# Eight gathered bags paced and summed by the DMA, and a reordered head, in a recommendation forward pass on 8 cores

### What does this kernel compute?

```python
x = _mlp(dense_x, bot, sigmoid_last=False)            # 13 -> 512 -> 256 -> 64
pooled = jax.vmap(lambda tab, ix: jnp.take(tab, ix, axis=0).sum(axis=1))(tables, indices)   # 26 tables of 12500 x 64
Tcat = jnp.concatenate([x[:, None, :], jnp.transpose(pooled, (1, 0, 2))], axis=1)
Z = jnp.einsum('bim,bjm->bij', Tcat, Tcat)
li, lj = jnp.tril_indices(27, k=-1)
R = jnp.concatenate([x, Z[:, li, lj]], axis=1)
return _mlp(R, top, sigmoid_last=True)                # 415 -> 512 -> 256 -> 1
```

### What was edited?

It does several things together.

- Gathers: the bags are summed in periods 2 to 21 in even steps (before: 1, 2 and then to 21), and the first gather too waits for a count of unpacked units, which is reached at the start of period 0. Of a bag's 20 indirect DMAs the first 4 write four buffers and the other 16 add to them in the DMA (`ALU.add`), each once the DMA before it on the same buffer has landed; VectorE reduces 4 rows in place of 20.
- Loads: the row numbers of the first two tables are a transfer of their own. Chunks of tables 0 and 1 are issued so that about two are under way. The seven loads of the bottom MLP are two, the four small ones of the top MLP are one.
- Zeros: GpSimd no longer clears `slots` and `newest` (128x4096 and 128x2048 elements); it clears one bank's width, and two DMAs copy it there.
- Head: the bottom layers all run between the count units, from unit 1 on; `sum_abs` of table 0 goes with every second unit; most of `sum_abs` of table 1 moves into period 0; the first split of table 0 stands before the one-hots of table 1; the second table's steps have later slots. The dense vector is copied to its slot at the end of period 0.

```diff
-HEAD_BAGS = 2
+SUMS = 4
+FIRST_BAG = 2
...
-    if n < HEAD_BAGS:
-        return n + 1
-    return HEAD_BAGS + (C - HEAD_BAGS - 1) * (n - HEAD_BAGS + 1) // (bags - HEAD_BAGS)
+    return FIRST_BAG + (C - 1 - FIRST_BAG) * n // (bags - 1)
...
+    BOT_WEIGHTS = K1 * NBOT[2] + K2 * D
+    BOT_COLS = BOT_WEIGHTS + K1 + K2 + 1
+    TOP_COLS = M2 + M1 + M2 + 1
+    dense_w_bot0 = inp("dense_w_bot0", [NBOT[0], B + NBOT[1]])
+    bottom_rest = inp("bottom_rest", [P, BOT_COLS])
+    top_small = inp("top_small", [P, TOP_COLS])
+    first_idx = inp("first_idx", [P, EARLY_TABLES * PG], I32)
+    count_idx = inp("count_idx", [P, (C - EARLY_TABLES) * PG], I32)
...
-        rows = sb(ctx, "rows", [P, RING, L, D])
+        rows = sb(ctx, "rows", [P, RING, SUMS, D])
...
-        BOT_FIRST = UNITS - K1 - 2
+        BOT_FIRST = 1
...
+        second_hi_slot = {5: 0, 6: 1, 8: 2}
+        second_lo_slot = {5: 0, 7: 1}
...
+        first_abs_slot = {0: (1, 1), 1: (1, 2), 2: (1, 3), 3: (2, 0), 4: (2, 1), 5: (2, 2), 6: (2, 3)}
...
-        early_slot = {ROWMAX_SLOT: 0, SPREAD_SLOT: 1, TOP_SLOT: 2, EXP_SLOT: 2, SCALE_SLOT: 3}
+        early_slot = {ROWMAX_SLOT: 3, SPREAD_SLOT: 4, TOP_SLOT: 5, EXP_SLOT: 5, SCALE_SLOT: 5}
...
-                sp.dma_start(idx[:, :], count_idx).then_inc(idx_in, 16)
+                sp.dma_start(idx[:, 0:EARLY_TABLES * PG], first_idx).then_inc(first_idx_in, 16)
+                load_chunk(0, 0)
+                load_chunk(0, 1)
+                for dst, src in bot_loads:
+                    sp.dma_start(dst, src).then_inc(bot_in, 16)
+                sp.wait_ge(chunk_loaded[0][0], 16)
+                sp.dma_start(idx[:, EARLY_TABLES * PG:], count_idx).then_inc(idx_in, 16)
+                load_chunk(0, 2)
+                sp.wait_ge(chunk_loaded[0][1], 16)
+                load_chunk(0, 3)
+                for q in range(NP):
+                    sp.wait_ge(chunk_loaded[q // 2][2 + q if q < 2 else q - 2], 16)
+                    load_chunk(1, q)
                 sp.dma_start(look[:, :, :], look_idx).then_inc(look_in, 16)
+                sp.dma_start(top_cols[:, :], top_small).then_inc(top_in, 16)
                 for q in range(NP):
-                    load_chunk(0, q)
+                    load_chunk(2, q)
                     if q == 1:
-                        with nc.allow_non_contiguous_dma(reason="small biases"):
-                            for dst, src in bot_loads:
-                                sp.dma_start(dst, src).then_inc(bot_in, 16)
-                for q in range(NP):
-                    load_chunk(1, q)
-                with nc.allow_non_contiguous_dma(reason="small biases"):
-                    for dst, src in small_top_loads:
-                        sp.dma_start(dst, src).then_inc(top_in, 16)
-                for t in range(2, C):
+                        for whole in (slots[:, :, :].rearrange("p s k -> p (s k)"),
+                                      newest[:, :, :, :, :].rearrange("p h s k i -> p (h s k i)")):
+                            pieces_of = whole.rearrange("p (a x) -> p a x", x=BANK)
+                            sp.wait_ge(zeros_made, 1)
+                            sp.dma_start(pieces_of, zeros[:, :].rearrange("p (a x) -> p a x", a=1).to_broadcast(
+                                [P, pieces_of.shape[1], BANK])).then_inc(slots_zeroed, 16)
+                for t in range(3, C):
                     for q in range(NP):
                         load_chunk(t, q)
...
+                    first = PERIOD_OF[n - 1] if n > 0 else 0
+                    periods = PERIOD_OF[n] - first
                     if n >= RING:
                         pool.wait_ge(bag_summed, n - RING + 1)
                         pool.sem_inc(pool_waited, 1)
                     for l in range(L):
-                        if n >= HEAD_BAGS and l % PACE == 0:
-                            first, periods = PERIOD_OF[n - 1], PERIOD_OF[n] - PERIOD_OF[n - 1]
+                        landed = gathered[n % RING][l % SUMS]
+                        if l % PACE == 0:
                             pool.wait_ge(unpacked, UNITS * (first + 1) + UNITS * periods * l // L + 1)
                             pool.sem_inc(pool_waited, 1)
+                        if l >= SUMS:
+                            pool.wait_ge(landed, 16 * (L // SUMS * (n // RING) + l // SUMS))
+                            pool.sem_inc(pool_waited, 1)
                         nc.gpsimd.indirect_dma_start(
-                            rows[:, n % RING, l, :], None, tables[n // TILES],
+                            rows[:, n % RING, l % SUMS, :], None, tables[n // TILES],
                             bass.IndirectOffsetOnAxis(ap=look[:, n, l:l + 1].bitcast(U32), axis=0),
-                            compute_op=ALU.bypass).then_inc(gathered[n % RING], 16)
+                            compute_op=ALU.bypass if l < SUMS else ALU.add).then_inc(landed, 16)
...
-                nc.gpsimd.memset(slots[:, :, :], 0.0).then_inc(slots_zeroed, 1)
-                nc.gpsimd.memset(newest[:, :, :, :, :], 0.0).then_inc(slots_zeroed, 1)
+                nc.gpsimd.memset(zeros[:, :], 0.0).then_inc(zeros_made, 1)
...
+                        if stage == 0:
+                            pe.wait_ge(dense_kept, 1)
...
-                    if 0 <= u - BOT_FIRST < K1:
+                    if 0 <= u - BOT_FIRST < len(bot_steps):
                         bottom(u - BOT_FIRST)
                 spread_max(0)
-                for i in range(K1, len(bot_steps)):
-                    bottom(i)
...
-                        act.wait_ge(slots_zeroed, 2)
-                        for h in range(TILES):
-                            nc.scalar.activation(slots[h * D:(h + 1) * D, :, 0],
-                                                 bot_banks[i % 2][0:D, h * P:(h + 1) * P], ACT.Relu, bias=bb2[:, :])
                         nc.scalar.activation(feats[0:D, 0, :], bot_banks[i % 2][0:D, 0:B], ACT.Relu,
-                                             bias=bb2[:, :]).then_inc(bot_act, 1)
+                                             bias=bb2).then_inc(bot_act, 1)
+                def slot_dense():
+                    act.wait_ge(slots_zeroed, 32)
+                    act.wait_ge(bot_act, len(bot_steps))
+                    for h in range(TILES):
+                        last = nc.scalar.copy(slots[h * D:(h + 1) * D, :, 0], feats[0:D, 0, h * P:(h + 1) * P])
+                    last.then_inc(dense_kept, 1)
+                sum_abs(0, 0)
                 for u in range(UNITS):
                     unpack_unit(0, u)
-                    if u < NP:
-                        sum_abs(0, u)
-                    if 0 <= u - BOT_FIRST < K1:
+                    if u % 2 == 0 and u // 2 + 1 < NP:
+                        sum_abs(0, u // 2 + 1)
+                    if 0 <= u - BOT_FIRST < len(bot_steps):
                         bottom_relu(u - BOT_FIRST)
-                for i in range(NP):
-                    if i < HI_BEFORE and i in HI_ON_ACT:
-                        make_hi(0, i)
-                    if K1 + i < len(bot_steps):
-                        bottom_relu(K1 + i)
-                    if i > 0:
-                        sum_abs(1, i - 1)
+                for q in range(HI_BEFORE):
+                    if q in HI_ON_ACT:
+                        make_hi(0, q)
+                sum_abs(1, 0)
                 for t in range(C):
                     for u in range(UNITS):
                         if t + 1 < C:
                             unpack_unit(t + 1, u)
                         if hi_slot.get(u + UNITS) in HI_ON_ACT:
                             make_hi(t, hi_slot[u + UNITS])
-                        if t + 1 < C and hi_slot.get(u) in HI_ON_ACT:
-                            make_hi(t + 1, hi_slot[u])
-                        if t == 0 and u == 0:
-                            sum_abs(1, NP - 1)
-                        if t + 2 < C and u in abs_slot:
+                        if t + 1 < C and (hi_slot if t > 0 else second_hi_slot).get(u) in HI_ON_ACT:
+                            make_hi(t + 1, (hi_slot if t > 0 else second_hi_slot)[u])
+                        if t == 0 and u in first_abs_slot:
+                            sum_abs(*first_abs_slot[u])
+                        if t > 0 and t + 2 < C and u in abs_slot:
                             sum_abs(t + 2, abs_slot[u])
+                        if t == 0 and u == UNITS - 1:
+                            slot_dense()
...
-                    dve.wait_ge(gathered[n % RING], 16 * L * (n // RING + 1))
+                    for a in range(SUMS):
+                        dve.wait_ge(gathered[n % RING][a], 16 * (L // SUMS) * (n // RING + 1))
...
-                for d in range(PAIRS):
+                for d in range(PAIRS - 1):
                     onehot_pair(0, d)
+                place_lookups(1, range(EARLY_TABLES, C))
+                onehot_pair(0, PAIRS - 1)
                 dve.wait_ge(consts_ready, CONSTS)
+                weight_columns(1)
```

(84 more changed lines are left out.)

### What does the profiler show before the change?

How to read it: one execution, slowest core, us unless ns; L and a number is a source line. 1 busy time by engine, 2 the same in 40 slices (tenths; PEclk the granted TensorE clock), 3 DMA queues, 4 the chain that set the end, 5 groups by cost and what they waited for, 6 DMA issues and landing times.

```text
span 556.1 us, 11779 instructions; the slowest of 8 cores (511.2 to 556.1 us)
## 1 busy us (share of the span) xinstructions
PE 428.7 (77%) x4604; PEld 328.0 (59%) x4604; DVE 467.0 (84%) x672; ACT 410.3 (74%) x611; POOL 227.2 (41%) x176
## 2 busy tenths in 40 slices
PE   0401067969699978897799969899879898889897
PEld 0200044746488756785587746687658676557795
DVE  6510067999999999999999999999999999999623
ACT  0701068976689996899899996899998899786035
POOL 8777200003445452435734543654444442444000
PEclk9999997998799998999899998899999999899999
DMA  8921006445355455455465455455455445424000
GB/s 231 318 56 28 12 17 217 134 166 174 118 201 160 159 167 174 145 191 176 131 191 178 143 180 176 143 179 177 144 179 181 161 153 181 153 90 166 21 1 0
DMA packets 19566, 80.23 MB, mean 144 GB/s; under 512 B 4893, under 2 KB 5163, under 8 KB 19384
## 3 DMA queue, kind: packets, MB, share of 16 engines
q1 hardware_dynamic: 14392, 74.23, 40.0%
q0 software_dynamic: 5120, 5.25, 4.2%
HBM read 79.46 MB, written 0.00 MB: 143 GB/s over the span
## 4 chain that ended last, share of the span: by engine, by line
DVE 43%; issue 24%; PE 20%; another core or an unknown queue 7%; ACT 6%; DVEq 0%; ACTq 0%
DVE parts L858 11%; PE ps L484 11%; DVE parts L849 9%; DVE onehot_p L811 8%; DVE onehot_c L819 8%; ACT absolute L641 3%; PE ps L470 3%; DVE newest L870 3%; ACT counts L632 1%; PE ps L543 1%; PE ps L523 1%; DVE feats L365 1%; PE ps L497 1%; PE ps L566 1%
## 5 line engine op out<-in xcount | busy, mean ns | idle before, releaser
L421 POOL DMA_INDIRECT rows<-table,look x160 | 218.6, 1366 | 284.9 <-ACT counts L632 252.9
L632 ACT CAST counts<-ps 128x990 int32<-128x990 f32 (+1 forms) x198 | 220.1, 1136 | 103.3 <-PE ps L470 51.5
L484 PE MATMUL ps<-counts,parts 128*128 128x256 fp8e3 x2156 | 292.6, 285 | 0.0
L484 PEld LDWEIGHTS ps<-counts,parts 128*128 128x128 f16 x2156 | 200.4, 99 | 53.4 <-issue 0.2
L470 PE MATMUL ps<-onehot_c,onehot_p 60*128 60x99 bf16 x1892 | 82.8, 215 | 74.5 <-issue 39.2
L470 PEld LDWEIGHTS ps<-onehot_c,onehot_p 60*128 60x128 bf16 x1892 | 51.7, 98 | 110.8 <-issue 63.0
L811 DVE TENSOR_TENSOR onehot_p<-iota_by_lane,place 128x1280 bf16<-128x1280 bf16 (+1 forms) x110 | 81.3, 739 | 4.0 <-remote 3.3
L858 DVE SCALAR_TENSOR_TENSOR parts<-raw_last,coef,parts 128x1792 f16<-128x1792 f32 (+1 forms) x44 | 81.2, 1848 | 0.4
L858 DVE SCALAR_TENSOR_TENSOR parts<-raw_first,coef,parts 128x1792 f16<-128x1792 f32 (+1 forms) x44 | 81.2, 1845 | 0.4
L641 ACT ACTIVATE absolute<-raw_first 128x1792 bf16<-128x1792 f32 (+1 forms) x44 | 66.7, 1515 | 0.7 <-ACT absolute L641 0.4
L641 ACT ACTIVATE absolute<-raw_last 128x1792 bf16<-128x1792 f32 (+1 forms) x44 | 66.6, 1514 | 0.6 <-issue 0.2
(11 more groups left out here) (59 smaller groups left out, 194.3 us busy)
## 6 DMA issues: line engine op xcount, KB each, us to landing
raw_first<-counted SPq DMA_DIRECT2D x33, 896.0 KB
raw_last<-counted SPq DMA_DIRECT2D x33, 896.0 KB
raw_first<-counted SPq DMA_DIRECT2D x11, 448.0 KB
raw_last<-counted SPq DMA_DIRECT2D x11, 448.0 KB
rows<-table,look POOLq DMA_INDIRECT x160
wt<-w_top SPq DMA_DIRECT2D x1, 1792.0 KB
wb<-w_bot SPq DMA_DIRECT2D x1, 512.0 KB
wt<-w_top SPq DMA_DIRECT2D x1, 512.0 KB
```

The costliest lines, as they stand in the source:

```text
L421: nc.gpsimd.indirect_dma_start(rows[:, n % RING, l, :], None, tables[n // TILES], bass.IndirectOffsetOnAxis(ap=look[:, n, l:l + 1].bitcast ...
L484: mm = nc.tensor.matmul(acc[t % 2][:, 0:B], parts[:, j, :], count_bytes[t % 2][:, j % COLS, 0:B, j // COLS], start=(j == 0), stop=(j == SP ...
L632: nc.scalar.copy(counts[t % 2][:, :, u * UG * GS:(u * UG + g) * GS].rearrange("p c (g h s) -> p h g c s", h=HALVES, s=HS), unit_ps[n % 2][ ...
```

### How fast was the old version?

| | |
|---|---|
| measured, median of 3 | 556.96 us (555.42 to 559.76) |
| profiled execution, its own time | 557.73 us |
| its span, slowest core (core 1) | 556.1 us |
| spans of cores 0 to 3 | 551.9, 556.1, 552.8, 555.7 us |
| spans of cores 4 to 7 | 512.1, 511.2, 513.3, 513.8 us |
| core 1, busy over the span | VectorE 467.0, TensorE 428.7, ScalarE 410.3, GpSimd 227.2 us |
| core 1, 160 to 300 us | VectorE 136.80, TensorE 123.73, ScalarE 124.67 of 140 us |
| core 1, 40 to 60 us | VectorE 0.00, TensorE 1.79, ScalarE 1.62, GpSimd 15.41 of 20 us; DMA share 0.13 |
| core 4, 40 to 60 us | VectorE 17.76, TensorE 16.58, ScalarE 17.94, GpSimd 16.65 of 20 us; DMA share 0.66 |
| first scale of table 0 ready (`coef`) | core 1 at 75.1 us, core 4 at 33.0 us |

### Did it help?

Faster: a run takes 5.9% less time than it did.

The changed kernel takes 524.43 us (median of 4, 523.18 to 526.03) against 557.66 us before in the same comparison: ratio 0.9406, 95% interval 0.9359 to 0.9454. Forecast were 493 us and a range of 483 to 520.

The account below looks back on a forecast made before the run. It took VectorE to bound the kernel from period 0 on, and die 0's stalls the head before that. With die 0 falling to die 1's time: 514 - 8 (head) - 13 (bags) = 493 us, range 483 to 520.

Parts of the forecast that it names:

- 42 us on this: Head: with no gather let out before period 0, die 0 falls to die 1's time, minus about 42 us.
- late instruction fetches: Head, die 0: TensorE and VectorE stalls blamed on instructions fetched late because of the flood of gathers; called not sure.
- the sum for the good die: Whole kernel, die 1: 514 us for its slowest core, less 8 and 13 us, gives 493 us.
- minus 8 us in the head: Index steps clear of the memset: some 4 us; bottom layers between units and earlier split: perhaps 4, less ScalarE's moved sums.
- minus 13 us for the bags: VectorE's eight bag reductions shrink from 2.4 to about 0.5 us: 15 us, 13 counted as TensorE follows close behind.
- counted these layers as a gain: Head: bottom layers between count units, together with the earlier split, save perhaps 4 us, less ScalarE's moved sums.
- burden only GpSimd, which has slack: Bags: adding in the DMA and waiting for landings load only GpSimd, with slack, and DMA engines half idle.
- strongest case against itself: Stalls come from loads or code and stay; late adding DMAs stall VectorE for 8 bags: about 565 us; any slowdown 0.03.

### Why was the prediction right in its main gain and wrong in its size?

**The main cause of the measured outcome is the pacing of the first 40 gathers.** Before, GpSimd issued the indirect DMAs of two bags back to back in the head, and the four cores of one die stood still for most of 25 to 70 us. With only the schedule and pacing of the gathers changed, the old kernel took 521.8 us; with everything else of the change kept, plain gathers and the two bags unpaced again it took 563.8 us, and paced 527.0 us. The prediction put 42 us on this; the die in question gained 37 us in the changed kernel (554.3 to 517.3 us), the rest being lost to what follows.

**Its mechanism was wrong.** The prediction called the stalls late instruction fetches. On the late core 1 of the old kernel two waits of ScalarE, which hold up the rest, end at 45.10 and 69.82 us, and no instruction packet was moved from 23.6 to 75.2 us. With the two bags unpaced again, a count unit of TensorE ended at 18.6 us, TensorE went on with three more groups of matmuls, and VectorE and ScalarE, which both waited for that unit, both started at 46.93 us. What came late was the signal between engines. On another core of that die TensorE itself spent 1.4 us on each instruction of a part of a count unit, so the late signal need not be all of it. Why the gathers do this stays open, and so does why they do it to one die: it was die 0 in the trace of the old kernel, and die 1 in later executions of the same kernel.

**The step that failed is the sum for the good die: minus 8 us in the head and minus 13 us for the bags.** In the medians of that die (cores 4 to 7) it measured plus 3.3 and plus 1.9 us: the die had ended at 512.7 us and now ends at 517.9 us.

- *Head, forecast -8, measured +3.3 us (table 0 pooled at 80.4 in place of 77.1 us).* The early start came: the index step fell from 3.59 us (core 1; 4.88 us on core 4) to 0.20 us, and core 4 made its first one-hots at 6.4 in place of 13.1 us. On core 1 the step had ended at 8.56 us, the memset of 3.56 us beside it at 8.49 us. The Trainium skill, page "SBUF — State Buffer", section "Who interferes with whom", says that VectorE in its two-port modes and GpSimd contend for one shared port pair, and that whoever issues first holds it for the whole instruction; the trace agrees, as far as one step beside one memset can show it. The start was then spent. The bottom layers, put between the count units, held TensorE for 5.1 us until their packed 579.5 KB had landed, and the layers' matmuls stood ahead of the first maximum, which came at 33.1 us on core 4. With their first four steps behind later count units and their last three behind that maximum it came at 27.0 us, and the kernel took 519.4 us, 5.1 us less. The prediction had counted these layers as a gain. In period 0 the 3 MB of zeros, copied by DMA in the middle of table 2's loads, made ScalarE wait 9.0 us for a chunk and VectorE 8.6 us; with the zeros behind the table that wait was gone, though the time fell by only 2.5 us (521.9, intervals overlap). Against the old kernel with its gathers paced, the changed one with the same plain gathers pooled table 0 6.5 us later (80.8 against 74.3 us, means of the cores).
- *Bags, forecast -13, measured +1.9 us between the first and the last table (410.5 in place of 408.6 us).* The reductions did save 14.3 us (8 of 0.59 in place of 2.38). But three or four bags on each core came late, and VectorE waited 15.2 us for them in the mean of the cores. The prediction said that adding and waiting "burden only GpSimd, which has slack". GpSimd's share of the span (62%) says so still; it is the average over bags of three periods and bags of two. In a bag of two periods, some 40 us, 20 DMAs of 2.01 us and a gap of 0.3 us are 46 us of work; the three bags of that kind are the late ones, and on some cores the last bag too. Most of it is the adding: with plain gathers of 1.58 us the waits fell to 3.4 us, though the long reductions came back and the time stayed (527.0 us). The rest is the schedule: the old kernel, plain and paced, waited 5.2 us. With gathers let out one period earlier the waits fell to 10.2 us and the time to 517.4 us, 7.0 us less.

The prediction's strongest case against itself was that the adding DMAs land late, period 0 stretches and the stalls stay, near 565 us. The first two happened; the stalls went. Had the range, whose end was 520 us, allowed for the first two alone, it would have held the 524.4 us.

### What carries over to other kernels?

A back-to-back series of gathers in an empty stretch looks free and can hold up the other engines (here for some 40 us): pace it, or test the kernel with and without it, and look at all cores, as one die may go free. When a limiting engine's work is handed to an engine with slack, compute the slack per deadline (here 20 DMAs in two periods) and not from its share of the span. Work moved "between" other work is only free if its inputs are there and if what waits behind it isn't the thing that the next stage starts with.

### What did the runs show of the hardware?

- Signals between engines of a core came late by up to 28 us, on the four cores of one die at once, while that core's GpSimd issued gathers every 1.2 us and for some 9 us after the last (on core 1 of the kernel before it ended at 60.7 us and the wait at 69.8 us). The records call such a wait "remote" or "issue". The DMA engines were idle most of that time (share 0.13 on core 1 from 40 to 60 us). In the paced kernels the longest "remote" wait was 5.0 us.
- A gather of 128 rows of 256 bytes makes 32 packets when it writes and 144 when it adds ((19,456 - 32 x 32) / 128). The Trainium skill, page "DMA: Bandwidth & Descriptors", section "SWDGE vs HWDGE vs iDMA", says that for DMAs issued from GpSimd software running on GpSimd computes the descriptors. The trace agrees in so far as more packets went with more of GpSimd's time: 2.01 us in the mean of 160 gathers of which 128 add, against 1.58 us where none does.
- While VectorE stood waiting for rows, GpSimd issued the next bag's plain gathers in about 1 us each, where the ones before it, adding and beside a busy VectorE, took 2.1 to 2.5 us. The two differences are not told apart here: the first four plain gathers of the run, beside a busy VectorE, took 2.71, 1.00, 3.00 and 0.94 us. Timeline of GpSimd, core 4, changed kernel:

```profile
93.49 2.48 POOL L441 DMA_INDIRECT rows<-table,look  x1 [0.30 <-issue]
96.28 2.14 POOL L441 DMA_INDIRECT rows<-table,look  x1 [0.30 <-issue]
98.72 1.00 POOL L441 DMA_INDIRECT rows<-table,look  x1 [0.30 <-issue]
100.03 0.97 POOL L441 DMA_INDIRECT rows<-table,look  x1 [0.31 <-issue]
```
